# One pair of mask matmuls for both heads of a narrow diagonal unit, and fourteen idle matmuls near the end

**Profiler page.** One profiled execution on the slowest core, in us unless ns is written; L12 is line 12 of the kernel. 1 busy time (PEld: TensorE's weight loads), 2 busy tenths in 40 slices (PEclk: granted clock), 3 DMA queues, 4 the chain that ended last, 5 costly groups with the idle time before them and its releaser, 6 DMA issues.

```text
span 238.1 us, 7274 instructions
## 1 busy us (share of the span) xinstructions
PE 226.4 (95%) x2752; PEld 139.2 (58%) x2752; DVE 201.1 (84%) x498; ACT 191.7 (81%) x433; POOL 93.6 (39%) x154
## 2 busy tenths in 40 slices
PE   6999999999999999999999999999999999999913
PEld 2686864774744545565666556656666666756511
DVE  2599999999999999999999999999898898810234
ACT  2385796987989888899898877599889899999720
POOL 7788926958225530214900020065120135345030
PEclk9999999999999999999999999999999999999975
DMA  5500000000000000000100000010000000000000
GB/s 153 156 6 0 6 4 3 3 3 3 0 3 5 3 0 4 0 3 3 47 3 2 4 0 4 4 44 3 1 3 4 5 1 25 0 28 4 0 22 25
DMA packets 6818, 3.48 MB, mean 15 GB/s; under 512 B 1656, under 2 KB 6656, under 8 KB 6784
## 3 DMA queue, kind: packets, MB, share of 16 engines
q1 hardware_dynamic: 6208, 2.56, 3.8%
q10 hardware_dynamic: 576, 0.46, 0.7%
HBM read 1.84 MB, written 1.05 MB: 12 GB/s over the span
## 4 chain that ended last, share of the span: by engine, by line
PE 91%; ACT 3%; DMA 2%; issue 1%; DVE 1%; POOL 1%; ACTq 0%; POOLq 0%; DVEq 0%
PE ctx_ps L1179 28%; PE ps L1154 21%; PE ps L1139 20%; PE ps L1199 5%; PE ps L1240 4%; PE ps L1271 3%; PE ps L1162 2%; PE ps L1233 2%; PE ps L1255 2%; PE ps L1249 2%; DMA w_sb<-in_L_attn_Wq 2%; ACT probs L804 1%; PE ps L1262 1%; PE ctx_ps L1187 1%; ACT w_sb L870 1%
## 5 line engine op out<-in xcount | busy, mean ns | idle before, releaser
L919 DVE TENSOR_REDUCE part_max<-ps 128x1 f32<-128x512 f32 (+3 forms) x288 | 170.0, 652 | 5.3 <-PE ps L1154 3.9
L804 ACT ACTIVATE probs<-ps 128x512 f32<-128x512 f32 x208 | 103.8, 608 | 11.0 <-PE ps L1139 10.1
L1154 PE MATMUL ps<-k_stack,q_stack 48*128 48x512 f32 (+6 forms) x320 | 81.7, 419 | 0.1
L1139 PE MATMUL ps<-q_stack,k_stack 64*128 64x256 f32 (+3 forms) x512 | 73.7, 317 | 0.1
L1179 PE MATMUL ctx_ps<-probs,v_aug 128*32 128x256 f32 (+3 forms) x1024 | 73.4, 399 | 0.0
L1139 PEld LDWEIGHTS ps<-q_stack,k_stack 64*128 64x128 f32 x512 | 52.3, 185 | 18.0 <-DVE part_max L919 7.8
L1154 PEld LDWEIGHTS ps<-k_stack,q_stack 48*128 48x128 f32 (+1 forms) x320 | 42.7, 184 | 24.2 <-DVE part_max L919 11.5
L801 ACT ACTIVATE probs<-ps 128x512 f32<-128x512 f32 (+3 forms) x96 | 40.5, 508 | 3.9 <-PE ps L1139 3.2
L774 POOL TENSOR_SCALAR_AFFINE_SELECT probs<-probs 128x512 f32<-128x512 f32 x32 | 20.2, 638 | 53.0 <-ACT probs L804 40.6
L1179 PEld LDWEIGHTS ctx_ps<-probs,v_aug 128*32 128x32 f32 x1024 | 25.8, 109 | 22.1 <-issue 6.1
L1162 PE MATMUL ps<-mask_half,ident_half 64*128 64x64 bf16 x256 | 23.1, 195 | 0.0
(11 more groups left out here) (100 smaller groups left out, 171.0 us busy)
## 6 DMA issues: line engine op xcount, KB each, us to landing
x_sb<-in_L_attn_hidden_states SPq DMA_DIRECT2D x3, 256.0 KB, 6.3
q_stack<-max_row SPq DMA_DIRECT2D x32, 2.0 KB
out_x<-result SPq DMA_DIRECT2D x2, 256.0 KB, 2.3
out_x<-result SPq DMA_DIRECT2D x4, 128.0 KB, 1.8
x_sb<-in_L_attn_hidden_states SPq DMA_DIRECT2D x2, 128.0 KB, 3.4
wmod<-in_L_wmod ACTq DMA_DIRECT2D x1, 256.0 KB, 5.0
q_stack<-max_row SPq DMA_DIRECT2D x16, 4.0 KB
wmod<-in_L_wmod ACTq DMA_DIRECT2D x1, 128.0 KB, 2.9
```

Source lines behind the costliest of these rows:

```text
L804: drained(act.activation(probs[:, :, prob_columns(b)].rearrange("p (n e) q -> p e n q", e=2)[:, e], bank.rearrange("p (n q) -> p n q", n=2 ...
L919: dve.tensor_reduce(part_max[:, n % 2, i, heads[0]:heads[-1] + 1:2, c], banks[:, 0, 0:len(heads) * width].rearrange("p (e k) -> p e k", k= ...
L1139: last = pe.matmul(out_at, k_stack[at:at + TILE, p, j * P:(j + 1) * P], q_stack[at:at + TILE, p // 2, tile + q0 // P:tile + tiles, p % 2, ...
L1154: last = pe.matmul(banks[:, 0, m * width:(m + 1) * width], q_stack[at:at + max_rows, p // 2, tile, p % 2, :], k_stack[at:at + max_rows, p, ...
```

**Old kernel.**

| | before |
|---|---|
| median of 3 runs | 238.07 us (237.72 to 238.26) |
| profiled execution: its own time | 239.92 us |
| its span | 238.1 us |
| mean granted TensorE clock | 0.981 |
| PE matmul busy | 226.4 us (95%), 2752 instructions |
| PE weight load busy | 139.2 us (58%) |
| DVE busy | 201.1 us (84%) |
| ACT busy | 191.7 us (81%) |
| POOL busy | 93.6 us (39%) |
| chain that ended last | PE 91%, ACT 3%, DMA 2%, DVE 1%, POOL 1%, issue 1% |
| mask matmuls (line 1162) | 256, 23.1 us busy, mean 195 ns |

**Reference program.**

```python
def _L0_attn_ref(hidden_states, Wq, Wk, Wv):          # B, S, D = 1, 2048, 128; H = 8 heads of hd = 16
    q = (hidden_states @ Wq.T).reshape(B, S, H, hd).transpose(0, 2, 1, 3)
    k = (hidden_states @ Wk.T).reshape(B, S, H, hd).transpose(0, 2, 1, 3)
    v = (hidden_states @ Wv.T).reshape(B, S, H, hd).transpose(0, 2, 1, 3)
    scores = jnp.einsum('bhqd,bhkd->bhqk', q, k) / scale
    scores = jnp.where(causal[None, None], scores, jnp.float32(-jnp.inf))
    probs = jax.nn.softmax(scores, axis=-1)
    context = jnp.einsum('bhqk,bhkd->bhqd', probs, v)
    return context.transpose(0, 2, 1, 3).reshape(B, S, D)
...
x = L0_attn_hidden_states
h = _layernorm(x, axis=-1) * (1 + ca) + sa
x = x + ga * _L0_attn_ref(h, L0_attn_Wq, L0_attn_Wk, L0_attn_Wv)
h = _layernorm(x, axis=-1) * (1 + cb) + sb
x = x + gb * _L0_ffn_ref(h, L0_ffn_gate_W, L0_ffn_expert_W, L0_ffn_out_W)   # softmax gate, experts, output product
return x
```

**Change tried.** On the diagonal, a narrow unit's two heads first both get their score matmuls, the first of them with start and the second without, and then two mask matmuls, each of which writes 64 columns of both heads at once (the mask is broadcast over the heads). Wide diagonal units keep two mask matmuls of 64 columns for their one head. A step ("warm", 3) is added behind the last context's add: fourteen matmuls of 512 bf16 columns of zeros into ctx_ps, which nothing reads. The estimates of a narrow diagonal unit and of the new step change with it.

```diff
@@ -72,7 +72,7 @@
 UNIT = 2 * P
 PROB_UNITS = 12
 PASS_UNITS = 1
-WARM = (8, 1, 2)
+WARM = (8, 1, 2, 14)
 
 WARM_NS = 420
 DRAIN = 97
@@ -258,8 +258,8 @@
         return [(s[2], w / 2.4 + 20)] * 2, [("act", 2 * w * 0.833 + 62)] + mask, 175
     if kind == "maxima":
         w = maxima_width(s[1], s[2], s[4])
-        t = w / 2.4 + 18 + (95 if s[4] == key_chunks(s[1]) - 1 else 0)
-        return [(s[3][0] % 2, t * len(s[3]))], [("vec", len(s[3]) * w * 1.042 + 63)], 145
+        t = (w / 2.4 + 18) * len(s[3]) + (70 + 27 * len(s[3]) if s[4] == key_chunks(s[1]) - 1 else 0)
+        return [(s[3][0] % 2, t)], [("vec", len(s[3]) * w * 1.042 + 63)], 145
     if kind == "probs_v":
         return [(None, sum(score_width(*batches[b]) * 4 / 2.4 + 8 for b in item_passes()[s[1]]))], [], PROBS_V_PASSES
 
@@ -267,7 +267,7 @@
         w = GROUPS[s[1]][1] * P
         return [(s[2] // 2, 2 * (w / 2.4 + 15))], [("act", w * 0.833 + 38 + 106 * s[3])], 200
     if kind == "warm":
-        return [(None, WARM_NS * WARM[s[1]])], [], 0
+        return [(None, (213 if s[1] == 3 else WARM_NS) * WARM[s[1]])], [], 0
 
     if kind in ("context", "context_t", "context_rows", "context_inv", "context_add", "max_t"):
         share = BLOCKS[s[1] // 2][1] / TG
@@ -317,7 +317,7 @@
     lead += token_stats("stats", 0) + [("silu",)] + token_stats("stats", 1) + [("weights",), ("spread_rows",)]
     lead += [("half_rows", 1), ("normalize", 0), ("modulation",), ("warm", 1), ("norm_t", 0), ("normalize", 1)]
     lead += [("warm", 2), ("project", 0, 1), ("project", 0, 0), ("norm_t", 1)]
-    contexts = [s for n in range(NI) for s in context_steps(n)]
+    contexts = [s for n in range(NI) for s in context_steps(n)] + [("warm", 3)]
     return lead, dict(
         C=contexts, F=[s for k in range(NB) for s in finish(k)],
         X=[(name, n) for n in range(NI) for name in ("max_reduce", "max_high", "max_sum", "max_t")],
@@ -361,6 +361,7 @@
                 needs[m] += [("spread", g, pair, 1) for g in groups_between(TG * m[4], min(TG * m[4] + TG - 1, tile))]
             needs[m] += [("half_rows", 1)]
             needs[m] += [("max_reduce", n - 2)] if n >= 2 else []
+    needs[("warm", 3)] = [("context_t", NI - 1)]
     for chain in [[("context_add", 2 * k + 1)] + finish(k) for k in range(NB)] + [
             token_stats("stats", g) + prepare(g)[:2] for g in range(NG)]:
         for s, t in zip(chain[1:], chain[:-1]):
@@ -401,7 +402,7 @@
     "PXMMMMXSSSPSMMMMFMMMSSPPMMSSMMSPMSMCXXSSSPSSXCSSSMFFMPPPCMMFFSSSSMPPMMMSMSPFCCMMSSSCMMPPSSXMMSSMPPSS"
     "SSSMMPPFMMMMSSSPPSMMSSSMMPPPCXXMSSSSMMPFFPMMFXSSSSFFSXFPPPSSSMMMMPCSSMMSSMPPMMMCSSCSSPPSSMMSMMSSXSXX"
     "PSSSSFXMMMPCFFMFFSSSSMPFPPMSMSSMMPMMSSMMSPFCMSMMSSSPMMSMSSSSPFFSSSSSSFFCCPPPFPFFPCXXXXFFCCCFFFFSSSSS"
-    "SPPPPPSSSPSSSSSSPPPPCFSSSSSFFFFPPPFCSSSFSSSPPPPPPPCCFFFCCFFFFFFFFFFFFFF")
+    "SPPPPPSSSPSSSSSSPPPPCFSSSSSFFFFPPPFCSSSFSSSPPPPPPPCCFFFCCCFFFFFFFFFFFFFF")
 
 
 def plan():
@@ -1154,14 +1155,15 @@
                         last = pe.matmul(banks[:, 0, m * width:(m + 1) * width],
                                          q_stack[at:at + max_rows, p // 2, tile, p % 2, :],
                                          k_stack[at:at + max_rows, p, c * BANK:c * BANK + width],
-                                         start=True, stop=c < diagonal_chunk)
-                        if c == diagonal_chunk:
-                            pe.wait_ge(const_ready, CONSTS["halves"])
-                            for half in range(2):
-                                column = (m + 1) * width - P + half * TILE
-                                last = pe.matmul(banks[:, 0, column:column + TILE],
-                                                 ident_half[at:at + TILE, half, :], mask_half[at:at + TILE, half, :],
-                                                 start=False, stop=half == 1)
+                                         start=m == 0 or c < diagonal_chunk, stop=c < diagonal_chunk)
+                    if c == diagonal_chunk:
+                        pe.wait_ge(const_ready, CONSTS["halves"])
+                        by_head = banks[:, 0, 0:len(heads) * width].rearrange("p (e k) -> p e k", k=width)
+                        for half in range(2):
+                            column = width - P + half * TILE
+                            last = pe.matmul(by_head[:, :, column:column + TILE], ident_half[at:at + TILE, half, :],
+                                             mask_half[at:at + TILE, half, :].unsqueeze(1).broadcast_to(
+                                                 [TILE, len(heads), TILE]), start=False, stop=half == 1)
                 elif step[0] == "probs_v":
 
                     for b in passes[step[1]]:
```

**Estimate beforehand.** TensorE, in the chain of waits for 91% of the span, was taken as the bound; 0.8 us (tail) + 0.9 us (masks) = 1.7 us gave 236.4, put at 236.6 us for the new banks, between 235.7 and 237.7.

**After the run.** Faster: a run takes 0.63% less time than it did.

The changed kernel took 236.91 us (median of 19 runs, 235.64 to 237.97) against 237.96 us of the kernel before, timed beside it: ratio 0.9937, 95% interval 0.9922 to 0.9952, or 1.5 us (1.1 to 1.9) less. A ratio goes by all the other runs of both kernels and is not that of the two medians, which is 0.9956 here, 1.05 us less. Timed a second time, beside the kernel before again, it took 235.78 us against 238.11: ratio 0.9901 (0.9874 to 0.9928), 2.4 us less. Why the two differ is a part of what follows.

What follows compares the result with a forecast made beforehand.

Steps and rivals of the forecast that it cites:

- masks' term: 32 narrow diagonal units lose two of four mask matmuls: 1.9 us of TensorE, of which half, 0.9 us, reaches the end.
- price of a unit: TensorE time saved in each narrow diagonal unit by two fewer mask matmuls and weight loads: 0.06 us.
- The four masks in 0.36 us: Profile row taken for one narrow diagonal unit's four mask matmuls, from the first's start to the last's end.
- The tail's mechanism: Idle matmuls fill TensorE's 4.11 us wait after the last context's turn; full clock holds to the end: 0.8 us saved.
- Transposes and logits: In the tail at full instead of half clock: transposes give back 0.2 us, logits some 0.15.
- the end of expert_scale: The result waits for it, not the products; it moves from 233.87 by only 0.35 us, so the result starts at 233.55.
- The price of an idle matmul: Each of fourteen, 512 columns at full clock: about half of the slow start's 0.42 us; together 3.0 us.
- strongest way to a slower kernel: New banks make TensorE wait some 2 us more over the middle, clock falls in the tail: 239.0 us; slower at 0.06.

**Why the prediction was right, and where it was off.**

The forecast was 236.6 us as the sum of two savings, 0.9 us from the masks and 0.8 us from the tail, less a little for the new bank choices. The measured 236.91 us, and 235.78 us in the second timing, lie in its range. The main cause of the outcome is the masks: with them alone the kernel took 236.44 us (ratio 0.9921), and the stretch from the first maxima matmul to the last context's turn fell from 211.75 to 210.16 us. The idle matmuls alone made 237.53 us (ratio 0.9964), by 8.22 instead of 8.86 us behind that turn. The two savings lie in different stretches and add up: in the changed kernel's trace they are 1.52 and 0.64 us, together 2.2 us. The shortest spans say the same: 235.9 us before, 235.4 with the idle matmuls alone, 234.5 with the masks alone, 233.8 with both.

**The masks' term was too small: about 1.5 us instead of 0.9.** The prediction put 0.06 us on each of the 32 narrow diagonal units, 1.9 us of TensorE in all, and let half of it reach the end because DVE and ScalarE are busy 84% and 81% of the time. The traces show 1.35 to 1.64 us at the end, depending on which two traces are compared (two traces of the same work differ by up to 0.17 us), or 0.04 to 0.05 us a unit on average. It is not spread evenly. Three units between 22 and 23 us moved all later work forward by 0.33 us. At 183 us two units shortened TensorE's own work by 0.16 us, but the products behind them then waited 0.25 instead of 0.15 us for an exponential, and 0.07 us was left. At 189 us two units were 0.22 us shorter and the products behind them, which wait for an exponential too, started no earlier. So a part is held back by ScalarE, as the prediction had it. What it had too low is at least the price of a unit: 0.08 to 0.11 us at these three places instead of 0.06. As an estimate from these places, which are not all, 32 units would be 2.6 to 3.5 us, of which 1.5 us are roughly a half; the share was not measured by itself. Summed over the whole middle, the waits of TensorE did not grow; what single places lost does not show in the sum. These are the largest waits of its weight loads, of the kernel before (waiter, what it waited for: us in total, times, longest us):

```profile
PEld ps L1154 <- DVE part_max L919: 11.5, 24, 0.8
PEld ps L1139 <- DVE part_max L919: 7.8, 16, 0.8
PEld ps L1154 <- ACT probs L804: 5.0, 15, 0.4
```

and of the changed kernel:

```profile
PEld ps L1155 <- DVE part_max L920: 9.2, 19, 0.8
PEld ps L1140 <- DVE part_max L920: 8.4, 17, 0.8
PEld ps L1155 <- ACT probs L805: 5.9, 17, 0.4
```

These rows make 24.3 us before and 23.5 after, and all waits of weight loads for DVE and ScalarE from 14 to 220 us make 46.9 and 46.8. Whether fewer weight loads or the end of the alternation between scores and masks brings the gain was not separated.

**A row was misread.** The four masks in 0.36 us at 62.31, called one narrow unit's, belong to two wide units: the score matmuls beside them have 512 columns. The narrow units stand elsewhere, as at 183 us, where two of them take 0.73 us before and 0.57 us after, scores and masks together. So the 0.06 us did not rest on the work that the change touches.

**The tail's mechanism was right, its size a little high: 0.64 us instead of 0.8.** The idle matmuls end 1.1 us before the normalized rows are there, as forecast, and the clock is full through the expert products, 1.07 us instead of 1.94. As forecast, too, the products left the path and the gate's DVE steps became its last link. Two terms were too favourable. Transposes and logits gave back 0.17 + 0.09 = 0.26 us, where 0.35 were put: the transposes' step on the chain went from 0.70 to 0.53 us, the logits' from 0.46 to 0.37. And the result starts 0.10 us behind the end of expert_scale, where 0.03 were put. Of the 0.87 us that the products gained, only 0.38 were worth anything.

**The price of an idle matmul was right.** It was put at about half of the 0.42 us of the slow start. Fourteen took 3.19 us from the first's start to the last's end, the last 0.38 of it its own duration, so (3.19 - 0.38) / 13 = 0.216 us from one to the next. The Trainium skill, in "TensorE: Matmul & The Clock Gate", section "Back-to-back issue gap", has columns / 2.4 + 2.5 ns for the isolated gap at the full clock, 0.216 us at 512 columns; the trace agrees.

**The banks did nothing that shows.** The prediction took a little off for them and made them its strongest way to a slower kernel. With the new estimates alone, and so the new bank choices, the kernel took 238.30 us (ratio 1.0004, 0.9982 to 1.0026). The new masks took 236.30 us with the bank choices of before (ratio 0.9926) and 236.44 with the new ones (0.9921).

**What the prediction did not have at all is the start.** That the traces show 2.2 us and the first timing 1.5 is explained, as far as the traces go, by the start, and there mostly by when the clock reaches its full level. Two traces of the same changed program differ by 1.7 us (spans 235.7 and 234.0): in one the clock was half from 7.34 to 10.76, sixteen projection matmuls took 1.94 us and the first maxima matmul started at 13.55 us; in the other they took 1.07 us and it started at 11.82. Behind that point they agree within 0.02 us. Not all of the 1.7 us is the clock: 0.41 us had been lost before it fell, as the first weights landed at 5.44 instead of 4.76 us and the normalized rows came later too. Two other traces, of kernels with the same start, in which these weights had landed at the same 4.97 us, show the clock by itself: full from 5.75 us in one and from 10.42 in the other, first maxima matmul at 12.31 and 13.35, 1.04 us apart. The kernel before has two groups of times, near 237.9 and 239.2 us, the changed one near 235.8 and 237.2; without the eight idle matmuls at the start the changed kernel took 236.65 us or more in each of seven runs, its spans 234.8 us or more. In the first timing 11 of 19 runs of the changed kernel took over 236.8 us, and nine of them had a span of the later group (235.0 us or more); of the kernel before 1 of 17 was late. In the second it was 0 of 6 against 5 of 17. The ratio of a timing so depends on these shares; the change in either group is about 2.1 us. So that the forecast of 1.5 us met the first timing's figure is luck, by two errors of opposite sign: the masks' term was too small, and the late starts of the changed kernel were not foreseen. The Trainium skill, in the same page, section "What's actually happening", says that the same kernel can start with a different count of slow matmuls from run to run; these traces agree, and the cost was about 1.0 to 1.3 of 234 us. Why the shares differed between the kernels in the first timing stays open: nothing in the start of the program was changed.

**What to carry to other kernels.**

Where one engine is in the chain for nine tenths of the time, read the price of a saving from the very work that is changed, and look for the wait that ends last behind each place rather than at the others' busy shares: here three units gave 0.33 us and two others nothing. At a tail that runs at half clock after an idle stretch, fill that stretch with work that ends before the next real one is due, and count the gain only up to the next link, here a chain of small DVE steps. When a change is worth less than the difference between an early and a late clock at the start, compare stretches between two fixed points of the traces beside the times.

**What the runs showed of the hardware that was not expected.**

- The start of the same program ran in two ways: the full clock was recorded from 3.93 to 5.75 us on in five traces, in one of which it fell back to half from 7.34 to 10.76, and from 10.42 or 10.66 on in two others. The row of granted clock prints 1.00 ahead of the first record, though the first eight idle matmuls followed each other at 0.43 us, the pace of 1.2 GHz: there the durations have to be read.
- Behind the same idle stretch of 4.1 us the clock fell at different points: in the kernel before ahead of the transposes (0.66 us for two), with the masks alone on the old banks behind them (0.49 us). With the stretch filled it fell behind the last product in both traces of the changed kernel, and at 231.03, amid the products, with the idle matmuls alone (1.48 us for sixteen instead of 1.07).
- Changing 325 of 687 choices of a PSUM bank moved the stretch between the first maxima matmul and the last turn by 0.03 us, less than two traces of the same work differ by (0.17 us).
